# Attention scores in seven PSUM banks: exps of 512 and 1536 columns, values two steps behind

**Profile.** One profiled execution on the slowest core, in us unless ns is written; L12 is line 12 of the kernel. 1 busy time (PEld: TensorE's weight loads), 2 busy tenths in 40 slices (PEclk: granted clock), 3 DMA queues, 4 the chain that ended last, 5 costly groups with the idle time before them and its releaser, 6 DMA issues. The chain is left out here.

```text
span 1102.7 us, 19354 instructions
## 1 busy us (share of the span) xinstructions
PE 928.5 (84%) x7589; PEld 520.4 (47%) x7589; DVE 664.3 (60%) x1147; ACT 648.5 (59%) x750; POOL 378.3 (34%) x280
## 2 busy tenths in 40 slices
PE   4498999999998999899799999693509999999960
PEld 2233333434432333443243443231509999999960
DVE  5936376267578348758626855137617777777727
ACT  1177977776778676778677678493003444433324
POOL 1445044044038425307804403403140233333321
PEclk8789999999999999999999999697658999999985
DMA  5468333223316505135332331510024455554238
GB/s 206 152 211 274 134 118 123 87 83 130 148 51 239 180 10 178 62 125 195 120 128 86 117 120 54 175 48 6 24 64 162 124 126 125 126 126 101 25 57 273
DMA packets 67094, 134.94 MB, mean 122 GB/s; under 512 B 8467, under 2 KB 40148, under 8 KB 66224
## 3 DMA queue, kind: packets, MB, share of 16 engines
q1 hardware_dynamic: 47520, 84.55, 23.6%
q0 software_dynamic: 19472, 49.04, 14.7%
HBM read 71.95 MB, written 61.95 MB: 121 GB/s over the span
## 5 line engine op out<-in xcount | busy, mean ns | idle before, releaser
L520 ACT ACTIVATE prob<-spsum 128x1024 f32<-128x1024 f32 x512 | 492.8, 1021 | 172.1 <-PE spsum L683 155.9
L707 PE MATMUL opsum<-prob,val 128*17 128x512 f32 x2048 | 272.5, 604 | 10.9 <-DVE oraw L939 10.2
L683 PE MATMUL spsum<-area_q 32*128 32x512 f32 x1536 | 141.9, 436 | 21.4 <-ACT prob L520 18.1
L683 PEld LDWEIGHTS spsum<-area_q 32*128 32x128 f32 x1536 | 73.2, 187 | 143.6 <-ACT prob L520 87.7
L683 PE MATMUL spsum<-stacks 32*128 32x512 f32 x1536 | 134.7, 428 | 5.6 <-ACT prob L520 5.1
L1117 POOL DMA_INDIRECT sum_scratch<-eo,add_idx x40 | 70.9, 1772 | 182.4 <-ACT eo L1217 175.4
L683 PEld LDWEIGHTS spsum<-stacks 32*128 32x128 f32 x1536 | 72.7, 184 | 121.0 <-ACT prob L520 73.6
L441 POOL TENSOR_TENSOR onorm<-oraw,oden 128x512 f32<-128x512 f32 x32 | 42.1, 1317 | 252.1 <-DVE oden L946 251.7
L410 POOL TENSOR_TENSOR square<-raw 128x512 bf16<-128x512 f32 x32 | 60.3, 1885 | 173.7 <-DVE raw L793 173.6
L946 DVE RECIPROCAL oden<-oden 128x256 f32<-128x256 f32 x64 | 112.2, 1753 | 2.2
L430 POOL DMA_INDIRECT dispatched<-res,scatter_idx x64 | 67.4, 1053 | 51.7 <-DVE scatter_idx L929 34.0
(11 more groups left out here) (168 smaller groups left out, 1121.9 us busy)
## 6 DMA issues: line engine op xcount, KB each, us to landing
split_scratch<-area_s POOLq DMA_DIRECT2D x56, 512.0 KB
stacks<-split_scratch SPq DMA_DIRECT2D x32, 512.0 KB
area_k<-in_w SPq DMA_DIRECT2D x16, 1024.0 KB
area_q<-split_scratch SPq DMA_DIRECT2D x28, 512.0 KB, 5.3
dispatched<-blank POOLq DMA_DIRECT2D x1, 5300.0 KB, 24.2
rows<-dispatched SPq DMA_DIRECT2D x8, 662.5 KB, 4.3
xT<-in_xT SPq DMA_DIRECT2D x4, 1024.0 KB, 8.4
res<-in_x SPq DMA_DIRECT2D x4, 1024.0 KB, 8.7
```

What stands on the lines that cost most here:

```text
L520: act.activation(prob[u % NPB][:], spsum[u % NSB][:].rearrange("p a n -> p (a n)"), ACT.Exp, scale=HD ** -0.5).then_inc(s_exp, 1)
L683: ins = pe.matmul(spsum[u % NSB][:, j % 2, :], kst[par][rows, a, P * kt:P * (kt + 1)], qst[par][rows, b, cols], start=i == 0, stop=i == 2 ...
L707: ins = pe.matmul(opsum[32 * j:32 * j + HD + 1, :], val[b % 2][:, kt, h0 + j, :], prob[(2 * s + j // 2) % NPB][:, HALF * (j % 2):HALF * (j ...
```

**Starting point.**

| what | value |
|---|---|
| median of three runs | 1104.1 us (1101.68 to 1106.07) |
| the profiled execution's own time | 1104.52 us |
| its span in the trace | 1102.7 us |
| TensorE matmul busy, over the span | 928.5 us (84%) |
| VectorE busy | 664.3 us (60%) |
| ScalarE busy | 648.5 us (59%) |
| TensorE, ScalarE, VectorE busy, 400 to 500 us | 93.96, 72.81, 67.75 us |
| granted TensorE clock, 400 to 500 us | 1.00 |
| the same, 700 to 780 us | 0.80 |

**Reference program.**

```python
q_mag, k_mag = softplus(x @ wq.T), softplus(x @ wk.T)          # per head, D = 16
q_embed = stack([q_mag * cos(qp), q_mag * sin(qp)])            # 2 * D = 32 rows a head
k_embed = stack([k_mag * cos(kp), k_mag * sin(kp)])
scores = einsum('bhsd,bhtd->bhst', q_embed, k_embed) / D ** 0.5
out = einsum('bhst,bhtd->bhsd', softmax(scores), v)
x = layernorm(x + out.reshape(B, S, C) @ wo.T)                 # then the experts
```

**Modification.** Jobs lose their own bank. The scores take seven banks: `lone` for the first head and two sets `trio` of three banks for the other three, used by even and odd steps. A step has an exp of 512 columns and one of 1536. The values product of step s runs in step s + 2, and there are three whole-step buffers of probabilities in place of four halves. A job in step s uses the first bank of the trio that step s + 1 will use: it waits for the exps of step s - 1, and the scores of step s + 1 wait until VectorE has read the job out. VectorE copies a block's output one step later in its list. The cut below leaves out the general path for large scores.

```diff
-        NPB, NSB = 4, 3
-        prob = [sb(f"prob{i}", [P, 2 * HALF]) for i in range(NPB)]
+        NPB = 3
+        prob = [sb(f"prob{i}", [P, GH * HALF]) for i in range(NPB)]
...
-        spsum = [ctx.enter_context(nc.psum_tensor(f"spsum{i}", [P, 2, HALF], F32)) for i in range(NSB)]
+        lone = ctx.enter_context(nc.psum_tensor("lone", [P, HALF], F32))
+        trio = [ctx.enter_context(nc.psum_tensor(f"trio{i}", [P, GH - 1, HALF], F32)) for i in range(2)]
         opsum = ctx.enter_context(nc.psum_tensor("opsum", [P, HALF], F32))
-        misc = ctx.enter_context(nc.psum_tensor("misc", [P, HALF], F32))
...
-            return banks[(n - late) % len(banks)] if n >= late else misc
+            return banks[(n - late) % len(banks)] if n >= late else trio[(step_of[job] + 1) % 2][:, 0, :]
...
-                    for u in (2 * s, 2 * s + 1):
-                        act.wait_ge(s_score, u + 1)
-                        if u >= NPB:
-                            act.wait_ge(s_pv, (u - NPB) // 2 + 1)
-                        act.activation(prob[u % NPB][:], spsum[u % NSB][:].rearrange("p a n -> p (a n)"),
-                                       ACT.Exp, scale=HD ** -0.5).then_inc(s_exp, 1)
+                    act.wait_ge(s_score, 2 * s + 1)
+                    if s >= NPB:
+                        act.wait_ge(s_pv, s - NPB + 1)
+                    act.activation(prob[s % NPB][:, 0:HALF], lone[:], ACT.Exp, scale=HD ** -0.5
+                                   ).then_inc(s_exp, 1)
+                    act.wait_ge(s_score, 2 * s + 2)
+                    act.activation(prob[s % NPB][:, HALF:], trio[s % 2][:].rearrange("p a n -> p (a n)"),
+                                   ACT.Exp, scale=HD ** -0.5).then_inc(s_exp, 1)
...
                 elif n >= early:
                     pe.wait_ge(s_free, n)
+                    if (s := step_of[job]) > 0:
+                        pe.wait_ge(s_exp, 2 * s)
...
                     scores(s, shifted)
                     for job in jobs_at(s):
                         run(job)
-                    if s > s0 or s and not shifted:
-                        values(s - 1)
+                    if s >= s0 + 2 or s >= 2 and not shifted:
+                        values(s - 2)
...
+                banks = [lone[:], *(trio[s % 2][:, j, :] for j in range(GH - 1))]
+                for job in jobs_at(s - 1):
+                    pe.wait_ge(s_free, number[job] + 1)
+                if s:
+                    pe.wait_ge(s_exp, 2 * s - 1)
                 for i, (a, b) in enumerate(TERMS):
                     for j in range(GH):
-                        if i == 0 and j % 2 == 0 and u >= NSB:
-                            pe.wait_ge(s_exp, u - NSB + 1)
-                        ins = pe.matmul(spsum[u % NSB][:, j % 2, :], kst[par][rows, a, P * kt:P * (kt + 1)],
+                        ins = pe.matmul(banks[j], kst[par][rows, a, P * kt:P * (kt + 1)],
                                         qst[par][rows, b, cols], start=i == 0,
                                         stop=i == 2 and not shifted)
-                        if i == 2 and not shifted and j % 2 == 1:
+                        if i == 2 and not shifted and j in (0, GH - 1):
                             ins.then_inc(s_score, 1)
...
             for s in range(first, last + 1):
-                if 0 < s <= NSTEP and s % TB == 0:
+                if 1 < s <= NSTEP + 1 and s % TB == 1:
                     read_outputs(s // TB - 1)
```

More of the change, by code:

```diff
@@ L232, in attention @@
         late = sum(len(jobs.get(s, ())) for s in range(first, NSTEP + 1))
-        banks = [misc, *(b[:, 0, :] for b in spsum)]
+        banks = [lone, trio[0][:, 0, :], trio[1][:, 0, :], trio[0][:, 1, :]]
+        step_of = {job: s for s in jobs for job in jobs[s]}
         def bank(job):
@@ L244, in sums_at @@
         def sums_at(s, part):
-            if s == NSTEP:
+            if s == NSTEP + 1:
                 return 2 * NG - 1
@@ L616, in group @@
                     if grp:
+                        values(s0 - 2)
                         values(s0 - 1)
@@ L663, in row_maxima @@
                             for i, (a, b) in enumerate(TERMS):
-                                ins = pe.matmul(misc[:], qst[par][rows, a, P * t:P * (t + 1)],
+                                ins = pe.matmul(lone[:], qst[par][rows, a, P * t:P * (t + 1)],
                                                 kst[par][rows, b, HALF * half:HALF * (half + 1)],
@@ L668, in row_maxima @@
                 pe.wait_ge(g_free, base + GEN + 1)
-                pe.transpose(misc[0:GH * TB, 0:P], gneg[:], ident[:]).then_inc(g_full, 1)
+                pe.transpose(lone[0:GH * TB, 0:P], gneg[:], ident[:]).then_inc(g_full, 1)
                 pe.wait_ge(g_row, 16 * GH * (grp + 1))
@@ L677, in scores @@
                 cols = slice(HALF * qh, HALF * (qh + 1))
+                banks = [lone[:], *(trio[s % 2][:, j, :] for j in range(GH - 1))]
[3 more added lines that the diff above has]
+                    pe.wait_ge(s_exp, 2 * s - 1)
                 for i, (a, b) in enumerate(TERMS):
                     for j in range(GH):
-                        rows, u = slice(ROWS * j, ROWS * (j + 1)), 2 * s + j // 2
-                        if i == 0 and j % 2 == 0 and u >= NSB:
-                            pe.wait_ge(s_exp, u - NSB + 1)
-                        ins = pe.matmul(spsum[u % NSB][:, j % 2, :], kst[par][rows, a, P * kt:P * (kt + 1)],
+                        rows = slice(ROWS * j, ROWS * (j + 1))
+                        ins = pe.matmul(banks[j], kst[par][rows, a, P * kt:P * (kt + 1)],
                                         qst[par][rows, b, cols], start=i == 0,
                                         stop=i == 2 and not shifted)
-                        if i == 2 and not shifted and j % 2 == 1:
+                        if i == 2 and not shifted and j in (0, GH - 1):
                             ins.then_inc(s_score, 1)
@@ L689, in scores @@
                     for j in range(GH):
-                        u = 2 * s + j // 2
-                        ins = pe.matmul(spsum[u % NSB][:, j % 2, :], row_ones[ROWS * j:ROWS * j + 1],
+                        ins = pe.matmul(banks[j], row_ones[ROWS * j:ROWS * j + 1],
                                         row_max[ROWS * j:ROWS * j + 1, cols], start=False, stop=True)
-                        if j % 2 == 1:
+                        if j in (0, GH - 1):
                             ins.then_inc(s_score, 1)
@@ L707, in values @@
                     ins = pe.matmul(opsum[32 * j:32 * j + HD + 1, :], val[b % 2][:, kt, h0 + j, :],
-                                    prob[(2 * s + j // 2) % NPB][:, HALF * (j % 2):HALF * (j % 2 + 1)],
+                                    prob[s % NPB][:, HALF * j:HALF * (j + 1)],
                                     start=kt == 0, stop=kt == TB - 1)
@@ L954, in general_maxima @@
                         dve.wait_ge(g_full, full + m + 1)
-                        dve.tensor_reduce(gmax[:, m:m + 1], misc[:], AX.X, ALU.max).then_inc(g_free, 1)
+                        dve.tensor_reduce(gmax[:, m:m + 1], lone[:], AX.X, ALU.max).then_inc(g_free, 1)
                     dve.wait_ge(g_free, free + GEN)
@@ L959, in general_maxima @@
                     dve.wait_ge(g_full, full + GEN + 1)
-                    dve.tensor_copy(grow[:], misc[0:GH * TB, 0:P]).then_inc(g_free, 1)
+                    dve.tensor_copy(grow[:], lone[0:GH * TB, 0:P]).then_inc(g_free, 1)
                     dve.wait_ge(g_free, free + GEN + 2)
```

**Forecast.** In the attention stage ScalarE's exps, 1.99 us a step, bound the kernel, with TensorE nearly level. Terms -15 + 10 + 10 + 25, about 30 us slower, less 5 for softplus, gave 1128 us, range 1088 to 1152.

**Outcome.** The edit cost 2.9% of the run time.

The changed kernel takes 1136.38 us, median of 8 runs (1134.15 to 1137.51), against 1103.74 us (8 runs): 1.0291 times the time before, 95% interval [1.0279, 1.0304]. The profiled execution spans 1136.4 us, 33.7 us more than before.

A forecast was written before the change was run, and what follows sets the result against it.

The forecast's parts named there:

- Steps without a job from 1.99 to 1.88 us, 15 us gained: Attention steps without a job: removing waits inside the scores and for values saves 15 us over some 150 steps.
- A projection no better than before, 1.9 to 2.0 us of idle ScalarE: Attention steps with a projection: projection, values and scores against 2.0 us of exps leave ScalarE 1.9 to 2.0 us idle.
- 13 projections and 3 router jobs at steps with remainder 1 by 8 lose 1.6 us each, 25 us, as the copy stands ahead of the read-out: Largest term, at those steps: next scores wait for values, output copy and read-out, 1.6 us more each, 25 us.
- VectorE late at adjoining token projections, 2 us six times, about 10 us: Two token projections in adjoining steps: VectorE comes late, some 2 us six times, about 10 us lost.
- About 50 small jobs at 0.2 us each, 10 us in all: Attention steps with small jobs: some 50 of them cost 0.2 us more each, 10 us in all.
- Softplus hides 5 us: Deduction from the summed loss: 5 us less for waits that softplus hides.
- The other side: a second step of slack absorbs the jobs' idle time: Attention jobs: slack absorbs most idle time, read-outs hide behind values, ending near 1085 us; chance of faster 0.22.

**Why the prediction was right in time and side, and where a step missed.**

The kernel became 2.9% slower because the next step's scores now wait until VectorE has read a job out, and VectorE often reads late. The largest piece, 22.3 us, is the order of two entries in VectorE's list: with the output copy put behind the job's read-out, and nothing else changed, the kernel took 1114.05 us instead of 1136.38. The next piece is the count: with that job run two steps later as well, the ratio to the kernel before fell from 1.0099 to 0.9967. That isn't the whole loss: in that kernel steps 2 to 224 of the 256 still took 618.2 us against 607.8, with 13.2 us of waits for the read-outs of token projections (`project`), and some 14 us won behind those steps made up for it. And the wait alone, put into the kernel before with its own job bank (and the copy behind the read-out), made that kernel 3.6% slower, so it isn't the shared bank as such.

- **Steps without a job from 1.99 to 1.88 us, 15 us gained.** Right for a step that nothing disturbs: 1.88 us. Of the two reasons given, a wait less inside the scores and a step less of waiting for values, the second counts: with the same seven banks and exps and the values one step behind again, such steps took 1.98 us on average. The sum is luck in part. 104 steps without a job in steps 2 to 224 gained 16.7 us, but 12.7 us of that lie in seven of them, whose values had waited for VectorE's output copy (10.2 us in the whole kernel before, 2.0 us after), which the prediction didn't have. The other 97 gained 4.0 us.
- **A projection no better than before, 1.9 to 2.0 us of idle ScalarE.** Right in kind, slightly low: 2.1 us against 1.86 us before.
- **13 projections and 3 router jobs at steps with remainder 1 by 8 lose 1.6 us each, 25 us, as the copy stands ahead of the read-out.** Right for the projections: the 13 lost 22.2 us, and mending that order alone gave back 22.3 us. The 3 routers' steps rose only from 3.7 to 4.2 us each, since they were long before; with the order mended they took 2.9 us.
- **VectorE late at adjoining token projections, 2 us six times, about 10 us.** Right in place, low in size: 15.4 us. The fourth token projection of a sequence lost 3.5 us, not 2, with a projection's split ahead of it in VectorE's list.
- **About 50 small jobs at 0.2 us each, 10 us in all.** This step failed. The small jobs proper lost little: 28 `norms` jobs 1.3 us, 24 turns and routers 2.3 us. But the 7 counts, taken for small jobs like the others, lost 18.5 us, 13.6 us of it at three of them. A count's matmul takes 0.16 us and its read-out 0.15 us; what counted was VectorE's list ahead of the read-out, at those three a reciprocal and half a layer norm, for which TensorE stood 3.9 to 4.3 us.
- **Softplus hides 5 us.** No run shows it. What came back lay elsewhere: 8.2 us behind the last exps and some 4 us in one shorter pause of ScalarE among the last 30 steps, which the prediction didn't have.
- **The other side: a second step of slack absorbs the jobs' idle time.** It absorbs some: with values one step behind again the turns took 37.4 instead of 33.0 us and the counts 37.0 instead of 33.2. It can't help where the scores themselves are held.

So the sum of 1128 us lies near in part by luck: the counts and small jobs cost 22.1 us together instead of 10, and the 12 us that came back behind step 224 cancel that.

The Trainium skill, page "Perfetto Trace Analysis", section "Matmuls", says that independent groups of matmuls should rotate through PSUM banks, so that the evacuation of one overlaps the matmuls of the next. The trace agrees: in the kernel before a job's bank was read out while the next scores filled others, and with that bank lent to the next scores 53.7 us of waits for read-outs appeared.

**What to carry to other kernels.**

When a buffer gets a second user, price not the read-out (here 0.15 to 0.69 us) but everything that stands ahead of it in the reader's own list at that place, and ask whether the reader there waits for something that the first engine does later. Moving the reader's other work only helps if no further waited-for read-out follows behind it. And the idle time of an engine that looks free (VectorE, 57% busy) says nothing of whether it is free when it is waited for.

**What the runs showed of the hardware that was not expected.**

A stall of TensorE cost more than its length here. In stretches of the changed kernel (us: busy of PE, PEld, DVE, ACT, POOL, each with instructions; granted clock; share and rate of DMA) TensorE does nothing from 287 to 291 us, behind the count, and the granted clock is 0.52 in the six microseconds behind that, nearly all of it at the lower of the two levels (1.2 GHz), then 1.00 again. The values behind the stall took 1.91 us instead of 1.05, and the step behind the count 3.42 us instead of 1.88.

```profile
287.00:291.00 4.00, 0.01 (x1) 0.00 (x0) 3.68 (x10) 0.96 (x1) 0.00 (x0) 0.86 0.00 0
291.00:297.00 6.00, 5.69 (x40) 1.99 (x40) 1.93 (x7) 2.52 (x4) 0.00 (x0) 0.52 0.00 0
297.00:303.00 6.00, 5.99 (x64) 2.78 (x60) 2.62 (x3) 5.23 (x6) 1.25 (x1) 1.00 0.01 3
```

```profile
292.89 1.91 PE L718 MATMUL opsum<-prob,val 128*17 128x512 f32 x8
```

The 8.2 us won behind the last exps go with two tiny VectorE operations. In the timeline before, two of them on 4 columns last 4.42 us each while GpSimd works through the weights:

```profile
762.24 4.50 POOL L447 TENSOR_TENSOR area_s<-area_k,area_s 128x2048 fp32r<-128x2048 f32 x1
762.34 4.42 DVE L994 TENSOR_TENSOR lnt<-lnt 128x4 f32<-128x4 f32 x1
766.69 4.50 POOL L447 TENSOR_TENSOR area_q<-area_k,area_q 128x2048 fp32r<-128x2048 f32 x1
766.79 4.42 DVE L995 TENSOR_SCALAR lnt<-lnt 128x4 f32<-128x4 f32 x1
```

After, the last block's normalisation comes one step later in GpSimd's list, behind the weights, so the weights run beside VectorE's statistics and reciprocals, and the same two take 0.16 and 0.17 us:

```profile
793.19 4.55 POOL L449 TENSOR_TENSOR area_s<-area_k,area_s 128x2048 fp32r<-128x2048 f32 x1 [7.75 <-ACT area_s L505]
...
804.23 0.16 DVE L1006 TENSOR_TENSOR lnt<-lnt 128x4 f32<-128x4 f32 x1
804.43 0.17 DVE L1007 TENSOR_SCALAR lnt<-lnt 128x4 f32<-128x4 f32 x1
```

The Trainium skill, page "SBUF — State Buffer", section "SBUF: two separate sides", says that VectorE and GpSimd share one pair of ports as an exclusive lock: a GpSimd instruction and a VectorE instruction with two inputs in SBUF, or in a two-port mode, exclude each other, and the one that starts first has the pair for its whole length. The trace agrees for these two operations: each starts 0.10 us behind GpSimd's instruction and ends 0.02 us behind it. In the kernel with the values one step behind again, GpSimd's old order and the 4.42 us are back, and the stretch is 79.8 us; no run changed that order by itself.
